# Three columns in one transfer: a ring of three steps in place of eight single columns

**Profiler page.** One profiled execution on the slowest core, in us unless ns is written; L12 is line 12 of the kernel. 1 busy time (PEld: TensorE's weight loads), 2 busy tenths in 40 slices (PEclk: granted clock), 3 DMA queues, 4 the chain that ended last, 5 costly groups with the idle time before them and its releaser, 6 DMA issues.

```text
span 482.0 us, 16005 instructions; the slowest of 8 cores (475.4 to 482.0 us)
## 1 busy us (share of the span) xinstructions
PE 466.2 (97%) x5903; PEld 433.2 (90%) x5906; DVE 321.5 (67%) x529; ACT 194.5 (40%) x605; POOL 103.2 (21%) x133
## 2 busy tenths in 40 slices
PE   8999999889999988799999999999999999999997
PEld 4799998578989977699999999999999999999997
DVE  3899998878877763466666666666555666666662
ACT  5599997678878874211111111111111111111110
POOL 6544444845444101000110000100100000000000
PEclk9999999999999999799999999999999999999999
DMA  8989994858887889567787778777687777876433
GB/s 214 338 301 332 293 300 155 209 130 203 216 198 197 212 194 233 162 178 224 215 218 214 210 207 219 221 218 224 201 217 224 220 223 205 227 219 203 176 133 132
DMA packets 39771, 103.81 MB, mean 215 GB/s; under 512 B 5648, under 2 KB 11792, under 8 KB 39696
## 3 DMA queue, kind: packets, MB, share of 16 engines
q1 hardware_dynamic: 39696, 102.78, 75.2%
HBM read 80.35 MB, written 22.41 MB: 213 GB/s over the span
## 4 chain that ended last, share of the span: by engine, by line
PE 89%; DMA 3%; issue 2%; DVE 2%; SPq 2%; POOL 1%; ACT 0%; DVEq 0%; ACTq 0%; POOLq 0%
PE bank L589 14%; PE bank L668 14%; PE bank L669 14%; PE bank L673 14%; PE bank L576 12%; PE bank L468 4%; PE bank L485 3%; PE bank L492 3%; PE bank L488 3%; PE bank L503 3%; PE bank L521 2%; DMA xa<-xt 2%; DMA xc<-x 1%; SPq L321 1%; PE bank L473 1%
## 5 line engine op out<-in xcount | busy, mean ns | idle before, releaser
L668 PE MATMUL bank<-mix_hi,w_v_hi 128*128 128x384 f32 x384 | 131.5, 342 | 0.0
L669 PE MATMUL bank<-mix_hi,w_v_lo 128*128 128x384 f32 x384 | 129.1, 336 | 0.0
L943 DVE TENSOR_TENSOR mix_sum<-bank,mixed 128x384 f32<-128x384 f32 (+2 forms) x100 | 76.0, 821 | 51.4 <-PE bank L589 51.1
L576 PE MATMUL bank<-pt_cols,xc 128*64 128x96 f32 x1536 | 75.4, 252 | 7.6 <-issue 4.3
L673 PE MATMUL bank<-mix_lo,w_v_hi 128*128 128x384 f32 x384 | 82.3, 335 | 0.0
L576 PEld LDWEIGHTS bank<-pt_cols,xc 128*64 128x64 f32 x1536 | 67.6, 139 | 13.8 <-issue 10.1
L458 POOL TENSOR_TENSOR e_in<-e_in,factor_t 96x384 f32<-96x384 f32 x24 | 23.0, 957 | 260.5 <-DMA e_in<-row_exps 235.7
L986 DVE SCALAR_TENSOR_TENSOR xo<-bank,bias_out,xo 128x384 f32<-128x384 f32 x96 | 56.8, 612 | 31.6 <-PE bank L673 31.6
L762 ACT COPY pt_rows<-bank 128x288 f32<-128x288 f32 x24 | 9.6, 400 | 159.0 <-PE bank L468 159.0
L668 PEld LDWEIGHTS bank<-mix_hi,w_v_hi 128*128 128x128 f32 x384 | 72.1, 188 | 0.1
L669 PEld LDWEIGHTS bank<-mix_hi,w_v_lo 128*128 128x128 f32 x384 | 72.2, 188 | 0.0
(11 more groups left out here) (67 smaller groups left out, 524.9 us busy)
## 6 DMA issues: line engine op xcount, KB each, us to landing
xc<-x SPq DMA_DIRECT2D x96, 192.0 KB, 4.2
xr<-x SPq DMA_DIRECT2D x96, 192.0 KB, 5.1
xo<-xt SPq DMA_DIRECT2D x24, 768.0 KB, 6.9
out<-xo SPq DMA_DIRECT2D x23, 768.0 KB, 4.0
xa<-xt SPq DMA_DIRECT2D x22, 768.0 KB, 9.6
row_exps<-e_rows SPq DMA_DIRECT2D x24, 144.0 KB, 4.6
e_in<-row_exps SPq DMA_DIRECT2D x24, 144.0 KB, 4.9
xa<-xt SPq DMA_DIRECT2D x8, 192.0 KB, 5.2
```

Of the source, the lines that this page charges most:

```text
L576: last = nc.tensor.matmul(bank[B_Z[s]][at:at + MIX_COLS, k * H:(k + 1) * H], xc[n % XC][:, k * P + at:k * P + at + MIX_COLS], pt_cols[i % ...
L668: nc.tensor.matmul(y, w_v[0][:, k, cols], mix_hi[g % 2][:, k, :], start=k == 0, stop=False)
L669: nc.tensor.matmul(y, w_v[1][:, k, cols], mix_hi[g % 2][:, k, :], start=False, stop=False)
L943: return nc.vector.tensor_tensor(mix_sum[g % 2][:, :, cols], bank[C_Z[r]][:, 0:KC * W].rearrange("c (k w) -> c k w", k=KC)[:, :, at], mixe ...
```

**Old kernel.**

| what | value |
|---|---|
| time, median of 3 runs | 485.11 us (484.37 to 485.28) |
| the profiled execution: span of its slowest core (core 0) | 482.0 us |
| spans of the other cores in it | 475.4 to 479.9 us |
| PE busy (TensorE matmul) | 466.2 us, 97% |
| DVE (VectorE), ACT (ScalarE), POOL (GpSimd) busy | 67%, 40%, 21% |
| queue of data transfers | 75.2% of 16 engines' span |
| column loads `xc<-x` | 96 transfers of 192 KB, 4.2 us to landing (median) |
| row loads `xr<-x` | 96 transfers of 192 KB, 5.1 us |

**Task.**

```python
def _cc_attention(q, k, v):
    sv = jnp.einsum('bhwc,bgwc->bhwg', q, k)          # scores along the column
    sv = jnp.where(eye, NEG_INF, sv)
    sh = jnp.einsum('bhwc,bhuc->bhwu', q, k)          # scores along the row
    a = jax.nn.softmax(jnp.concatenate([sv, sh], axis=-1), axis=-1)
    av, ah = (a[..., :H], a[..., H:H + W])
    yv = jnp.einsum('bhwg,bgwc->bhwc', av, v)
    yh = jnp.einsum('bhwu,bhuc->bhwc', ah, v)
    return yv + yh
q = einsum('bhwc,cd->bhwd', x, Wq) + bq               # D = 64
k = einsum('bhwc,cd->bhwd', x, Wk) + bk
v = einsum('bhwc,cd->bhwd', x, Wv) + bv               # 512 channels
out = _cc_attention(q, k, v) * gamma + x
```

**Change tried.** The ring holds three steps of three columns (9 columns) in place of 8 single columns. One transfer loads a step's three columns: they are neighbours in memory, so each of the 96 image rows is one run of 6 KB in place of three of 2 KB. It waits until the last column of the step that held the buffer is mixed. To make room, the last quarter of the raw W_v moves into the space of `kq`, and its load goes behind the last column scores. The first load of `xr1` waits for step 30 to end, in place of that step's first column. The matmuls are the same.

```diff
-    XC = 8
+    XC = 3
...
-    xc_low = [low.tensor(f"xc{i}", [P, C]) for i in range(2 * S, XC)]
-    w_v_raw = low.tensor("w_v_raw", [P, KC, C])
+    xc_low = low.tensor("xc2", [P, S, C])
+    w_v_raw = [low.tensor(f"w_v_raw{k}", [P, C]) for k in range(KC - 1)]
...
-    xc = [b.tensor(f"xc{i}", [P, C]) for i in range(S)]
+    xc = [b.tensor("xc0", [P, S, C])]
...
-    xc += [b.tensor(f"xc{i}", [P, C]) for i in range(S, 2 * S)] + xc_low
+    xc += [b.tensor("xc1", [P, S, C]), xc_low]
...
+    w_v_raw.append(c.tensor(f"w_v_raw{KC - 1}", [P, C]))
...
-        def load_xc(i, s):
-            n = i * S + s
-            if n >= XC:
-                wait_col_mixed(n - XC)
-            sp.dma_start(xc[n % XC][0:H, :], x[:, n, :]).then_inc(xc_loaded[n % XC], 16)
+        def load_xc(i):
+            if i >= XC:
+                sp.wait_ge(col_mixed[S - 1], i - XC + 1)
+            sp.dma_start(xc[i % XC][0:H, :, :], x[:, i * S:(i + 1) * S, :]).then_inc(xc_loaded[i % XC], 16)
...
-        for k in range(KC):
+        for k in range(KC - 1):
             load_w_v(k)
         for g in range(GR):
             if g >= GR - 2:
-                for s in range(S):
-                    load_xc(g - (GR - 2), s)
+                load_xc(g - (GR - 2))
             keep_exps(g)
...
             elif g == 1 and r == 0:
-                for c in range(S):
-                    wait_col_mixed(W - XC + c)
+
+                sp.wait_ge(col_mixed[S - 1], (GC - 1) // XC * XC + 1)
...
         for i in range(2, GC):
-            for s in range(S):
-                load_xc(i, s)
+            load_xc(i)
             if i == EARLY:
+
                 sp.wait_ge(col_scores_made, GC)
+                load_w_v(KC - 1)
             if i >= EARLY:
                 early[i - EARLY]()
...
             for s in range(S):
-                n = i * S + s
-                pe.wait_ge(xc_loaded[n % XC], (n // XC + 1) * 16)
+                if s == 0:
+                    pe.wait_ge(xc_loaded[i % XC], (i // XC + 1) * 16)
```

More of the change, by code:

```diff
@@ L312, in load_xa @@
                 sp.dma_start(bias_out[:, :], b_v).then_inc(bias_out_loaded, 16)
-        def wait_col_mixed(n):
-            sp.wait_ge(col_mixed[n % S], n // S + 1)
-        def load_xc(i, s):
-            n = i * S + s
-            if n >= XC:
-                wait_col_mixed(n - XC)
-            sp.dma_start(xc[n % XC][0:H, :], x[:, n, :]).then_inc(xc_loaded[n % XC], 16)
+        def load_xc(i):
+            if i >= XC:
+                sp.wait_ge(col_mixed[S - 1], i - XC + 1)
+            sp.dma_start(xc[i % XC][0:H, :, :], x[:, i * S:(i + 1) * S, :]).then_inc(xc_loaded[i % XC], 16)
         def keep_exps(g):
@@ L327, in load_w_v @@
         def load_w_v(k):
-            sp.dma_start(w_v_raw[:, k, :], w_v_in[:, k, :]).then_inc(w_v_loaded[k], 16)
+            sp.dma_start(w_v_raw[k][:, :], w_v_in[:, k, :]).then_inc(w_v_loaded[k], 16)
         for g in range(GR):
             load_xa(g)
-        for k in range(KC):
+        for k in range(KC - 1):
             load_w_v(k)
@@ L430, in _ @@
         for i in range(XC):
-            nc.gpsimd.memset(xc[i][H:P, :], 0.0).then_inc(padded, 1)
+            nc.gpsimd.memset(xc[i][H:P, :, :], 0.0).then_inc(padded, 1)
         pool.wait_ge(padded, PADS)
@@ L576, in mix_cols @@
                         last = nc.tensor.matmul(bank[B_Z[s]][at:at + MIX_COLS, k * H:(k + 1) * H],
-                                                xc[n % XC][:, k * P + at:k * P + at + MIX_COLS],
+                                                xc[i % XC][:, s, k * P + at:k * P + at + MIX_COLS],
                                                 pt_cols[i % 2][:, s * H:(s + 1) * H], start=True, stop=True)
@@ L754, in make_w_v_high @@
                 act.wait_ge(w_v_loaded[k], 16)
-                nc.scalar.activation(w_v[0][:, k, :], w_v_raw[:, k, :], ACT.Copy,
+                nc.scalar.activation(w_v[0][:, k, :], w_v_raw[k][:, :], ACT.Copy,
                                      scale=gam[:, :]).then_inc(wv_hi_made, 1)
@@ L934, in make_w_v_low @@
                 dve.wait_ge(wv_hi_made, k + 1)
-                nc.vector.scalar_tensor_tensor(w_v[1][:, k, :], w_v_raw[:, k, :], gam[:, :],
+                nc.vector.scalar_tensor_tensor(w_v[1][:, k, :], w_v_raw[k][:, :], gam[:, :],
                                                w_v[0][:, k, :].bitcast(FP32), ALU.mult, ALU.subtract).then_inc(
```

**Forecast.** PE was taken to set the end, never idle from 206 us on, so only the column stage and its hand-over could change. 485.1 - 1 (column waits) - 1 (issue stall) = 483.1 us, range 479.0 to 488.0.

**Effect.** Slower: a run takes 1.1% more time than it did.

The changed kernel took 490.07 us (median of 4 runs, 488.98 to 490.94) against 485.0 us before (484.37 to 485.28): a ratio of 1.0112, 95% interval 1.0087 to 1.0137. It is slower by 1.1%.

What follows compares the result with a forecast made beforehand.

Steps and rivals of the forecast that it cites:

- the stall of 2.53 us in the last column step: Last column step: PE's issue stall within a column, perhaps instruction fetch, given an even chance of going; 1 us taken off.
- the 4.2 us named there: Last column step: 2.53 us of stall plus 1.8 us for the slow 40 matmuls behind it, given as 4.2 in all.
- The waits for columns: The 22 us after the middle of the column stage: of PE's 3.0 idle us, about 1 was to go.
- the rate: Crowded column steps: 6 KB rows at 317 GB/s against 247 for 2 KB; DMA time a step 2.7 us instead of 3.2.
- The counterweight: Column ring: whole-step freeing leaves two steps' lead (5 us, before 5.9), and the first column waits for all three.
- The strongest way to slower: Crowded steps: landing takes 6 us, PE waits 1 us in each of five and its pace drops; ends near 490 us.
- The late w_v quarter: Crowded column steps: loading this quarter there was to give 0.8 us back against the DMA backlog's fall from 3.4 to 0.8.

**Why the prediction was wrong.**

The forecast was 483.1 us, slightly faster, with 479 to 488 as its range; the kernel took 490.07, ratio 1.0112.

**The main cause** was not in the sum at all. Loading three columns at once let TensorE wait once a step instead of three times, which took 64 instructions out of its queue. TensorE gets its instructions in blocks of 256, and at the border of some blocks it stands still for the next one (the stalls lie 256 instructions, or a multiple, apart, and each follows a packet of the instruction queue). The 64 instructions moved these borders: one fell into the first projection of the row stage, where all eight cores now stood for 1.2 to 3.1 us (2.4 on average) and none had before; on the slowest core it was 3.10 us, with the DMA engines full, followed by half pace. The numbers that show it: with three transfers a step in place of the one, the kernel was at 1.0104 with one wait a step and at 1.0017 with 64 waits more that were already met. The changed kernel itself, with 96 more such waits and nothing else changed, was at 1.0015, and had no stall in the projection. With 64 more it had none there either, and the average core lost 1.1 us to the kernel before in place of 5.5, but its slowest core stayed late (1.0109; see what stays open).

**The step that failed** is the 1 us taken off for the stall of 2.53 us in the last column step, which the forecast gave "an even chance of going". The forecast saw that stall and its 1.6 us of half pace, took it for instruction fetch behind full queues, and did not ask where it would be after an edit to TensorE's own instructions. The stall did go from that place, on all cores; others came two steps earlier and in the projection. Issue waits rose from 3.8 to 5.6 us a core and the half pace from 1.7 to 3.0 us: 3.1 of the 5.5 us by which the average core became later. The gain of 1 us put down for it was a loss of about 3. (The working has a slip too: half of the 4.2 us named there is 2.1, not 1.)

**The waits for columns** were to fall by about 1 us; PE's waits for transfers rose from 0.6 to 2.6 us a core, nearly all of them for columns. The term mis-sized is the rate: 6 KB rows were to move 317 GB/s at full share, as in the first stage, in place of the 247 of 2 KB rows. The 247 was core 0's, the lowest of eight: over all cores 2 KB rows moved 265 GB/s at full share at 145 to 168 us, and the 6 KB rows 269. In the crowded steps, at 168 to 190 us, it was 233 with either. Fewer, longer rows eased nothing where it mattered. Why rows of 6 KB are slower here than in the first stage was not tried.

**The counterweight** was named rightly but weighed wrongly. That a load goes out only two steps ahead and that the first column waits for all three does lengthen waits: with three transfers awaited together they are 3.8 us a core, with the same awaited singly 1.3. But these waits are nearly free in this kernel: with 5.3 us of them a core and the instruction stalls down to 0.5, the time was level with before (1.0017). The kernel before has its block borders at the same instructions and 0.6 us of waits for transfers with 3.8 of stalls. The likely reason, not tested by itself, is that TensorE's instructions come in while it waits for data, so that the two kinds of waiting share the same time. A step more of lead, by a fourth buffer, did not help either (1.0184).

**The strongest way to slower**, 490 us by 1 us of waiting in each of five steps and a lower pace, came near the number by another road: waits for transfers made 2.0 us of the 5.5, not five.

**The late w_v quarter**, the part of W_v that the change loads in the crowded steps, was counted as 0.8 us of DMA time taken back. Done alone to the kernel before it cost 484.45 against 482.76 us, ratio 1.0025 (1.0005 to 1.0045). Undone alone in the changed kernel it brought no clear gain (1.0100).

**What stays open.** With 64 extra waits and one transfer, the average core was nearly back (480.0 us against 478.9), but the slowest core was not (ratio 1.0109), and no profile caught a late core. Three small transfers with the same instructions on TensorE were at 1.0017, and one transfer with 96 extra waits at 1.0015, so as far as these four executions show it takes both the large transfer and that place of the stalls; more is not known. That the stalls are instruction refills rests on three things: a packet of the instruction queue passes 1.3 to 1.9 us before each of them ends, those counted in the last steps and the projection lie 256 instructions or a multiple apart, and they moved by as many instructions as were added. Why one border costs 3 us and the next nothing is open: in the changed kernel the DMA share was 0.86 to 1.04 during the five long projection stalls and 0.52 to 0.71 during the three short ones, but the stall of 2.53 us in the last column step of the kernel before stood at a share of 0.59.

**What to carry to other kernels.**

An edit that adds or removes instructions on the engine that sets the end, even waits that are already met, moves the points where it stands for its instructions; when the change is worth 1%, look in the trace for "issue" idle time inside runs of equal matmuls, before and after, and count in how many instructions it moved. Before blaming a data change, run it with dummy waits, and with more than one number of them: here the old instruction count alone did not bring the slowest core back, and 32 waits more did. And do not add up waits of different kinds as if each were a loss: what counts is what TensorE lacks last, and a wait for data can hide a wait for instructions.

**What the runs showed of the hardware.**

- TensorE's issue stalls lie 256 instructions, or a multiple of it, apart, and each of the 91 stalls of 0.7 us and more in five traces ends 1.3 to 1.9 us after a 16 KB packet of the instruction queue has passed. The longest was 3.1 us in the changed kernel and 5.3 us in the one with the W_v quarter loaded early again. In the changed kernel these stalls and half pace (5.6 and 3.0 us a core) are worth more than the waits for transfers (2.6).
- Most borders cost nothing: behind 215 us, in the row stage, some 26 packets a core pass before the end, in the kernel before and in the changed one, and no core has an issue stall there.
- The clock fell behind some stalls and not behind others: in the changed kernel it fell behind the projection stalls of 2.8 to 3.1 us on five cores (0.67 to 0.86 on average at 206 to 215 us) and stayed at 1.00 behind those of 1.2 to 1.7 us on the other three.
- Waits that are already met cost no visible time on TensorE: with 96 of them added to the changed kernel, 32 waits more than the kernel before has, the average core took 478.7 us against 479.1 of the kernel before.
- With the DMA engines full, transfers issued a step earlier did not land in time to start anything earlier: on one core each the matmuls of step 27 began at 181.44 us with the earlier issue and at 181.46 without, and the wait for these columns was 1.3 us a core against 0.7.
- Rows of 6 KB in place of 2 KB hardly changed the rate at full share: means of eight cores of 265 and 269 GB/s in the steady column steps, and 233 in both kernels in the crowded ones. One core is a poor measure of it: in the kernel before it ran from 247 to 283.
